# Two of four, full 32-bit down products and a split last store in the last feed-forward part

**Profile.** How to read it: one execution, slowest core, us unless ns; L and a number is a source line. 1 busy time by engine, 2 the same in 40 slices (tenths; PEclk the granted TensorE clock), 3 DMA queues, 4 the chain that set the end, 5 groups by cost and what they waited for, 6 DMA issues and landing times. The chain is left out here.

```text
span 1000.6 us, 18851 instructions
## 1 busy us (share of the span) xinstructions
PE 841.5 (84%) x6846; PEld 710.9 (71%) x6846; DVE 741.7 (74%) x1561; ACT 393.7 (39%) x760; POOL 441.3 (44%) x582
## 2 busy tenths in 40 slices
PE   5789898898668968878889599999999989899963
PEld 4677777775557757667777478788887878788763
DVE  5678887876648635996565578888778677999894
ACT  2333433342343353334333264554345553333320
POOL 3123333322342347777774835665643313333332
PEclk9999999997869979999999877987679879999986
DMA  7000000000000158899986523111110000000001
GB/s 252 2 2 12 12 12 2 12 12 12 12 11 2 44 159 263 267 292 311 307 258 198 172 61 101 49 47 52 48 31 0 0 1 1 1 1 22 22 1 42
DMA packets 58315, 77.69 MB, mean 78 GB/s; under 512 B 9698, under 2 KB 50925, under 8 KB 58232
## 3 DMA queue, kind: packets, MB, share of 16 engines
q1 hardware_dynamic: 30968, 40.92, 13.0%
q0 software_dynamic: 9856, 18.92, 6.6%
q10 hardware_dynamic: 17408, 16.78, 4.9%
HBM read 61.88 MB, written 23.07 MB: 85 GB/s over the span
## 5 line engine op out<-in xcount | busy, mean ns | idle before, releaser
L520 POOL DMA_INDIRECT work<-xnd,rows_at x128 | 133.3, 1041 | 49.6 <-issue 32.6
L940 PE MATMUL ZO<-parts 128*128 128x256 f32 x288 | 88.6, 308 | 25.4 <-DVE parts L1531 7.5
L446 POOL TENSOR_SCALAR_AFFINE_SELECT work<-work 128x256 f32<-128x256 f32 x128 | 52.9, 438 | 121.4 <-ACT work L653 121.4
L437 POOL TENSOR_SCALAR veps<-mv 128x2 f32<-128x2 f32 x64 | 18.7, 293 | 189.6 <-DVE mv L1492 189.3
L1907 DVE TENSOR_TENSOR work<-work,S 64x256 f32<-64x256 f32 x128 | 54.2, 424 | 59.9 <-ACT work L779 55.2
L653 ACT ACTIVATE work<-S 128x768 f32<-128x768 f32 x64 | 51.6, 811 | 95.7 <-PE S L1014 95.7
L941 PE MATMUL ZO<-parts 128*128 128x256 f32 x288 | 82.9, 288 | 0.0
L942 PE MATMUL ZO<-parts 128*128 128x256 f32 x288 | 82.8, 288 | 0.0
L940 PEld LDWEIGHTS ZO<-parts 128*128 128x128 f32 x288 | 56.1, 195 | 33.9 <-issue 13.3
L940 PE MATMUL S<-xr,parts 128*128 128x512 f32 x192 | 79.1, 412 | 0.8 <-issue 0.8
L619 POOL TENSOR_TENSOR parts<-work,parts 128x512 fp32r<-128x512 f32 x32 | 44.1, 1378 | 80.3 <-ACT parts L896 80.3
(11 more groups left out here) (316 smaller groups left out, 2468.9 us busy)
## 6 DMA issues: line engine op xcount, KB each, us to landing
yd<-work ACTq DMA_DIRECT2D x64, 256.0 KB
raw<-in_experts SPq DMA_DIRECT2D x74, 192.0 KB, 3.5
work<-in_experts SPq DMA_DIRECT2D x36, 192.0 KB
lg_all<-in_experts SPq DMA_DIRECT2D x18, 192.0 KB
raw<-in_ffn SPq DMA_DIRECT2D x2, 1536.0 KB, 7.2
xnd<-attn_w SPq DMA_DIRECT2D x8, 256.0 KB, 2.1
shd<-work SPq DMA_DIRECT2D x8, 256.0 KB, 2.3
work<-xnd,rows_at POOLq DMA_INDIRECT x128
```

Source lines behind the costliest of these rows:

```text
L446: last = pool.affine_select(out=diagonal, in_=diagonal, compare_op=ALU.is_ge, fill=0.0, base=0, pattern=[[0, 2], [1, P]], channel_multipli ...
L520: pool.indirect_dma_start(xg[:, i % RING, b, :], None, xnd[:], bass.IndirectOffsetOnAxis(ap=rows_at[:, 2 * i + b:2 * i + b + 1], axis=0), ...
L940: pe.matmul(dst, a(0), b(0), start=start, stop=False, skip_group_check=True)
```

**Timings so far.**

| | us |
|---|---|
| time, median of 3 runs (lowest to highest) | 1043.09 (1038.96 to 1043.93) |
| span of the profiled execution | 1000.6 |
| VectorE busy, 870 to 960 us, summed from nine windows of 10 us | 81.9 |
| TensorE busy, the same windows | 84.8 |
| the six-way comparisons (L2094), 870 to 1001 us | 28.8 in 17 instructions |
| the tally additions (L2108, L2109), the same stretch | 21.9 in 48 instructions |
| the masking (L2110), the same stretch | 23.9 in 24 instructions |

**Computes.**

```python
def _sparsify_2to4(h):
    B, S, I = h.shape
    g = h.reshape(B, S, I // 4, 4)
    a = jnp.abs(g)
    _, idx = jax.lax.top_k(a, 2)
    pos = jnp.arange(4)
    mask = (pos == idx[..., 0:1]) | (pos == idx[..., 1:2])
    return (g * mask.astype(g.dtype)).reshape(B, S, I)
h = jax.nn.silu(jnp.einsum('bsh,hi->bsi', x, w_gate)) * jnp.einsum('bsh,hi->bsi', x, w_up)
h_sparse = _sparsify_2to4(h)
return jnp.einsum('bsi,ih->bsh', h_sparse, w_down)
...
x = x + _layernorm(_L1_ffn_ref(_layernorm(x, axis=-1), L1_ffn_w_gate, L1_ffn_w_up, L1_ffn_w_down), axis=-1)
```

**Modification.** The four magnitudes are ordered in pairs: the larger and the smaller of each pair, and which came first, are computed for the first pair at step 3 of four and for the second at the next step; then one double-width comparison sets the larger of the first pair against the smaller of the second and the smaller of the first against the larger of the second. Their sum, with and without the two "first wins" marks, says for each member whether it is kept. The larger and smaller magnitudes lie where the raw gate and up weights were. The down products take the masked block and the down weights in full 32 bits, four products a step in place of twelve, and the two rounding steps of the hidden block on ScalarE and GpSimd go. The down weights are no longer split; they arrive by a transfer of their own. TensorE runs the down products six steps behind the gate and up products, before five. The statistics of the first half of a unit wait for that half's products alone, and are taken one step later in the next unit. The rows of the last unit are stored in two halves.

```diff
-        c1 = view([P, 1, 512], BF16)
-        c2 = view([P, 2, 512], BF16)
-        c3 = view([P, 3, 512], BF16)
-        tallies = [view([P, 512], BF16) for _ in range(2)]
+        first_wins = view([P, 2, 512], BF16)
+        plus = view([P, 2, 512], BF16)
+        minus = view([P, 2, 512], BF16)
+        across = view([P, 512], BF16)
         rewind()
         view([P, NT, D])
...
         lastw = parts[:, 0:NI * 2 * BW].rearrange("p (n k w) -> p n k w", n=NI, k=2)
-        hsp = parts[:, NI * 2 * BW:].rearrange("p (k j t) -> p k j t", k=2, j=4)
+        ordered = raw[:, :, 0:2 * KC * P]
...
+        down_rows = (raw[:, :, 2 * KC * P:BW], lg_all[:].rearrange("p i e -> p (i e)").rearrange("p (n d) -> p n d", d=D))
...
                     sp.wait_ge(s["f_wl"], NSH + RING)
-                sp.dma_start(raw[:], io["ffn"][half * RING:(half + 1) * RING].rearrange("n p w -> p n w")
-                             ).then_inc(s["w_ffn"], 16)
-            for u in range(NUNIT):
-                sp.wait_ge(s["d_x"], u + 1)
-                sp.dma_start(out[u * 512:(u + 1) * 512, :].rearrange("(n p) d -> p n d", p=P),
-                             x_sb[:, 4 * u:4 * u + 4, :]).then_inc(s["o_out"], 16)
-            sp.wait_ge(s["o_out"], 16 * NUNIT)
+                blocks = io["ffn"][half * RING:(half + 1) * RING].rearrange("n p w -> p n w")
+                sp.dma_start(raw[:, :, 0:2 * KC * P], blocks[:, :, 0:2 * KC * P]).then_inc(s["w_ffn"], 16)
+                sp.dma_start(down_rows[half], blocks[:, :, 2 * KC * P:BW]).then_inc(s["w_down"], 16)
+            stores = [(4 * u, 4) for u in range(NUNIT - 1)] + [(NT - 4, 2), (NT - 2, 2)]
+            for i, (at, n) in enumerate(stores):
+                sp.wait_ge(s["d_x"], i + 1)
+                sp.dma_start(out[at * P:(at + n) * P, :].rearrange("(n p) d -> p n d", p=P),
+                             x_sb[:, at:at + n, :]).then_inc(s["o_out"], 16)
+            sp.wait_ge(s["o_out"], 16 * len(stores))
...
             base += 4 * NB
-            for i in range(STEPS + 4):
-                u, n = divmod(i, NI)
-                if i >= 4:
-
-                    k = i - 4
-                    pool.wait_ge(s["d_hh"], k + 1)
-                    pool.tensor_tensor(hsp[:, 1, k % 4, :], hb[:, k % 8, :], hsp[:, 0, k % 4, :],
-                                       ALU.subtract).then_inc(s["d_hl"], 1)
-                if i == 5:
-                    ln_event(ln_at["out", NB - 1], cp)
-                if i == 6:
-                    ln_event(ln_at["res", NB - 1], cp)
-                if i < STEPS and u and n in (5, 6):
-                    ln_event(base + 2 * (u - 1) + n - 5, cp)
-            for k in range(2):
-                ln_event(base + 2 * (NUNIT - 1) + k, cp)
+            ln_event(ln_at["out", NB - 1], cp)
+            ln_event(ln_at["res", NB - 1], cp)
+            for k in range(2 * NUNIT):
+                ln_event(base + k, cp)
...
                 act.wait_ge(s["w_ffn"], 16 * (n // RING + 1))
-                act.activation(lastw[:, n, 0, :], raw[:, n % RING, :], ACT.Copy).then_inc(s["f_wh"], 1)
+                act.activation(lastw[:, n, 0, 0:2 * KC * P], raw[:, n % RING, 0:2 * KC * P], ACT.Copy
+                               ).then_inc(s["f_wh"], 1)
...
                 act.wait_ge(s["d_h"], i + 1)
-                if i % 4 == 0 and i:
-                    act.wait_ge(s["d_cmp"], i // 4)
+                if i >= 4:
+                    act.wait_ge(s["d_cmp"], (i - 4) // 2 + 1)
                 act.activation(ab[:, i % 4, :], hb[:, i % 8, :], ACT.Abs).then_inc(s["d_abs"], 1)
-            def high_hidden(i):
-                act.wait_ge(s["d_hs"], i + 1)
-                if i >= 4:
-                    act.wait_ge(s["d_dn"], i - 3)
-                act.activation(hsp[:, 0, i % 4, :], hb[:, i % 8, :], ACT.Copy).then_inc(s["d_hh"], 1)
-
             silu(0)
-            for i in range(STEPS + 3):
-                if i < STEPS:
-                    magnitudes(i)
-                if i >= 3 and i % 4 != 3:
-                    high_hidden(i - 3)
+            for i in range(STEPS):
+                magnitudes(i)
                 if i == 2:
                     head_rows_copy(NB)
                 if i + 1 < STEPS:
                     silu(i + 1)
                 if i == 9:
                     final_input_copy(NB - 1)
-                if i >= 3 and i % 4 == 3:
-                    high_hidden(i - 3)
...
                 u, n = divmod(i, NI)
-                pe.wait_ge(s["d_hl"], i + 1)
+                pe.wait_ge(s["d_hs"], i + 1)
                 if i == 0:
+                    pe.wait_ge(s["w_down"], 32)
                     pe.wait_ge(s["c_hv"], NB)
                 if i == NI:
                     pe.wait_ge(s["c_xall"], NB + 1)
                 if n == 0 and u >= 2:
                     pe.wait_ge(s["d_x"], u - 1)
-                rows_down((u + 1) % 2, lambda k: hsp[:, k, n % 4, :], lambda k: lastw[:, n, k, 2 * KC * P:BW],
-                          n == 0, n == NI - 1).then_inc(s["d_dn"], 1)
-
-
-            for i in range(STEPS + 5):
+                for t in range(4):
+                    bank, o = ROWS[2 * ((u + 1) % 2) + t // 2], (t % 2) * D
+                    last = pe.matmul(bank[:, o:o + D], hb[:, i % 8, t * P:(t + 1) * P], down_rows[n // RING][:, n % RING, :],
+                                     start=n == 0 and t % 2 == 0, stop=n == NI - 1, skip_group_check=True)
+                    if n == NI - 1 and t == 1:
+                        last.then_inc(s["d_half"], 1)
+                last.then_inc(s["d_dn"], 1)
+
+
+            for i in range(STEPS + 6):
                 if 2 <= i < STEPS:
                     hidden(i)
                 if i == 2:
@@ -1473,8 +1461,8 @@
                     output_rows(NB)
                 if i == 9:
                     final_input_transposes(NB - 1)
...
                 dve.wait_ge(s["f_wh"], NSH + n + 1)
-                dve.tensor_tensor(lastw[:, n, 1, :], raw[:, n % RING, :], lastw[:, n, 0, :],
-                                  ALU.subtract).then_inc(s["f_wl"], 1)
+                dve.tensor_tensor(lastw[:, n, 1, 0:2 * KC * P], raw[:, n % RING, 0:2 * KC * P],
+                                  lastw[:, n, 0, 0:2 * KC * P], ALU.subtract).then_inc(s["f_wl"], 1)
...
                 if i >= 8:
-                    dve.wait_ge(s["d_hl"], i - 7)
+                    dve.wait_ge(s["d_dn"], i - 7)
                 dve.tensor_tensor(hb[:, i % 8, :], sgl[i % 2], S[2 + i % 2][:], ALU.mult).then_inc(s["d_h"], 1)
-            def compare(dst, j, i):
-
-                dve.wait_ge(s["d_abs"], i - i % 4 + j + 1)
-                return dve.tensor_tensor(dst, ab[:, 0:j, :], bc(ab[:, j:j + 1, :], [P, j, 512]), ALU.is_ge)
-
-
-            c01, c02, c12, c03, c13, c23 = c1[:, 0], c2[:, 0], c2[:, 1], c3[:, 0], c3[:, 1], c3[:, 2]
-            rules = (((c01, c02, ALU.add), (c03, ALU.add), ALU.is_ge, 2.0),
-                     ((c12, c13, ALU.add), (c01, ALU.subtract), ALU.is_ge, 1.0),
-                     ((c23, c02, ALU.subtract), (c12, ALU.subtract), ALU.is_ge, 0.0),
-                     ((c03, c13, ALU.add), (c23, ALU.add), ALU.is_le, 1.0))
+            def order_pair(q, p):
+
+                dve.wait_ge(s["d_abs"], 4 * q + 2 * p + 2)
+                one, two = ab[:, 2 * p, :], ab[:, 2 * p + 1, :]
+                for k, op in ((3 * p, ALU.max), (1 + p, ALU.min)):
+                    dve.tensor_tensor(ordered[:, k, :], one, two, op)
+                dve.tensor_tensor(first_wins[:, p, :], one, two, ALU.is_ge).then_inc(s["d_cmp"], 1)
+
+            def compare_pairs(q):
+
+                dve.wait_ge(s["d_cmp"], 2 * q + 2)
+                ch(dve.tensor_tensor(plus, ordered[:, 0:2, :], ordered[:, 2:4, :], ALU.is_ge))
+                ch(dve.tensor_tensor(across, plus[:, 0, :], plus[:, 1, :], ALU.add))
+
+            def tallies():
+                both = bc(across.unsqueeze(1), [P, 2, 512])
+                dve.tensor_tensor(minus, both, first_wins, ALU.subtract)
+                ch(dve.tensor_tensor(plus, both, first_wins, ALU.add))
+
+            rules = ((plus[:, 0, :], ALU.is_ge, 2.0), (minus[:, 0, :], ALU.is_ge, 1.0),
+                     (minus[:, 1, :], ALU.is_le, 0.0), (plus[:, 1, :], ALU.is_le, 1.0))
             def sparsify(i):
-                (a, b_, op), (c, op2), keep, least = rules[i % 4]
-                tally = tallies[i % 2]
-                if i >= 2:
-                    dve.wait_ge(s["d_hs"], i - 1)
-                ch(dve.tensor_tensor(tally, a, b_, op))
-                ch(dve.tensor_tensor(tally, tally, c, op2))
+                tally, keep, least = rules[i % 4]
                 dve.scalar_tensor_tensor(hb[:, i % 8, :], tally, least, hb[:, i % 8, :],
                                          keep, ALU.mult).then_inc(s["d_hs"], 1)
...
-                if k == 0:
+                if k:
                     dve.wait_ge(s["d_dn"], NI * (u + 1))
+                else:
+                    dve.wait_ge(s["d_half"], u + 1)
```

(42 more changed lines are left out.)

**Forecast.** TensorE was to become the bound at 4.55 us a step. Loop gain of 5 to 6 us less about 3 of waits, tail about 5 plus 2, conversions 1: about 10 us, giving 1033 us, range 1024 to 1042.

**Effect.** The kernel needs nearly the same time, 0.42% less.

The change made the kernel faster by 0.4%: the median is 1039.9 us (1032.01 to 1050.87, 20 runs) against 1043.68 us (1038.64 to 1054.23, 20 runs) of the kernel before, a ratio of 0.9958 with a 95% interval of 0.9937 to 0.9978. By this ratio, which leaves out a few slower executions, that is 4.4 us (the medians of all runs lie 3.8 us apart), where 10 us had been forecast.

What follows compares the result with a forecast made beforehand.

Steps and rivals of the forecast that it cites:

- the bound of the loop: Loop of steps: TensorE needs 4.55 us a step and becomes the bound; 0.2 us less a step, 5 to 6 us over 28.
- the tail: Behind the last product: last down product starts about 5 us earlier; halved statistics wait and last store give about 2 us.
- 3 us of waits: Loop of steps: waits for the first masked block after each group of four give back about 3 us.
- narrower weight conversions: Weight conversions in the last feed-forward part: being narrower, they give 1 us.
- What makes VectorE faster: Loop: fewer additions and no GpSimd subtraction; selection falls from 12.5 to 10.4 us for four steps, VectorE to about 4.2 a step.
- Half statistics and half store: Tail: the halved statistics wait and the halved last store together give about 2 us.
- The way to the other side: Loop: late masks, 4 us in each of eight groups, 32 us, outweigh gains; about 1057 us; slower by over 0.5%: 0.12.

**Why the prediction was right about the bound of the loop and wrong about the tail.**

The forecast was 10 us: 5 to 6 us in the loop of steps less 3 us of waits, about 7 us in the tail and 1 us from narrower weight conversions. Measured were 4.4 us, and the step that failed is the tail; the loop gave more than forecast.

**Main cause of the measured time.** The change gains 7.3 us in 28 steps (the first three of the 32 set aside) and loses 3.5 us behind the last one. The gain comes from the full 32-bit down products, with which the rounding of the masked block goes, and so GpSimd's subtraction, which ran beside VectorE and stretched VectorE's operations. With the old selection put back and the rest of the change kept, the same operations took VectorE 58.7 us in six groups of four steps, before 76.4 us; VectorE no longer set the pace, and the last 20 steps took 4.49 us each, with the whole change 4.57 us and before 4.77 us. The loss comes from the new order of the selection: the last four masks come together 11.9 us after the last product, where the first came after 4.8 us before; TensorE stands idle for 7.60 us, and runs the last sixteen products partly at half its clock. The new selection costs more than it gives: with the old one the last part was 8.5 us shorter, 12.4 us below the kernel before.

**How much of the loop is the subtraction's: open.** With a GpSimd subtraction that nobody needs added to the old selection and the full 32-bit products, the selection took VectorE 70.5 us, and the 28 steps rose from 123.6 to 132.0 us. But 7.6 of these 8.3 us lie in the first eight steps, where TensorE waited 5.8 us for a norm that VectorE finished late (0.8 us without the subtraction); in the last 20 steps TensorE never waited and took 4.53 us each. That the subtraction stretches VectorE is shown; that nothing else of the rounding held the kernel before at 4.77 us is not.

**The bound of the loop: right, its gain mis-sized.** TensorE was forecast to become the bound at 4.55 us a step, and a step without a wait took 4.48 us; four full 32-bit products take about 1.73 us, forecast 1.75. Of the waits for masks, forecast at 3 us, some 2.2 us came. The forecast gain less these waits was 2 to 3 us, and 7.3 us came. The 0.2 us a step came in the last 20 steps (3.9 us); the first eight gave 3.4 us, which the forecast did not treat apart: TensorE waited 3.9 us there before, 2.6 us of it for a norm of VectorE, and 1.0 us after. By estimate 1.7 us of the loop's gain are one set of down products that moved behind it, as these run a step later. This surplus of some 4.7 us over the forecast is luck; without it the miss in the tail would have left no gain.

**What makes VectorE faster: half right.** The prediction let the selection fall from 12.5 to 10.4 us for four steps and put this down to the smaller number of additions as well as to GpSimd. The new selection takes 57.1 us in six groups of four steps, the old one 58.7 us with the rounding gone and 76.4 us with it. So the ordering by pairs saves VectorE hardly anything; the missing rounding saves nearly all, and where the subtraction alone was put back, 11.8 of these 17.7 us returned. The section "Who interferes with whom" of the page "SBUF — State Buffer" of the Trainium skill says that an operation of VectorE with both inputs in SBUF contends with a GpSimd instruction that reads SBUF. The traces agree: a masking takes 0.69 us alone and 1.72 us beside the subtraction, while the product, whose second input is in PSUM, keeps 0.65 to 0.69 us in each of these kernels.

**The tail: wrong.** The claim was that the last down product starts 5 us sooner, since the two rounding stages behind each masked block go, and that the halved statistics wait and the halved last store give 2 us. The two stages did go, but the claim took the masks to be where they were; the last down product ended 22.8 us after the last product and not 18.9 us, so 3.9 us later. The new loop makes the last mask of a group no later (14.4 against 14.9 us after the last product), yet makes the first wait for the whole ordering of its group, and in the last group also for 4.4 us of the third unit's norms, which VectorE does first. Before, the down products of that group ran between the masks; now there are 6.9 us of them (16 at 0.43 us) that cannot start sooner. In the loop the six steps of lag hide this; behind the last step nothing does. With those norms moved behind the last masks the tail fell from 36.3 to 30.5 us, 2.3 us below the kernel before.

**The clock in the tail: not in the prediction.** The sixteen products took 10.10 us. With TensorE kept busy through the wait by products that nobody reads they took 7.17 us, at a granted clock of 1.00, and the tail fell by 2.95 us. The Trainium skill, page "TensorE: Matmul & The Clock Gate", section "What's actually happening", names two states of the clock, and in its words "the default state is throttled, and activity releases the throttle". The trace agrees: 0.50 after the idle stretch, 1.00 again before the products end. This price is no difference from the kernel before by itself, whose TensorE spent 8.5 of its 11.9 busy us in the tail at 0.50 too.

**Half statistics and half store: mis-sized.** The statistics of the last unit start 0.8 us before its last down product has ended, which is the gain of the halved wait. The halved store gained nothing that shows: from the end of the last addition to the end of the span it is 6.4 us with 256 KB and was 6.1 us with 512 KB.

**The way to the other side** was that waits for masks would outweigh the gains, 4 us in each of eight groups. The mechanism is the one that occurred, but at that size in the last group only, with 7.6 us; the waits in the loop were 0.6 to 1.0 us. The 1057 us given for it do not come out of its terms: with 32 us of waits in place of 3 us, the forecast 1033 us become about 1062 us. What the narrower weight conversions gave to the time was not separated; each takes VectorE 0.69 us instead of 0.95 us.

It stays open what the new selection would do with the old rounded down products, since this was not run, and which part of the 1.9 us that the old selection's loop is shorter than the new one's goes beyond TensorE's waits for masks.

**What to carry to other kernels.**

A pipeline that is rearranged for its steady loop has to be read again at its last pass: ask when the first result of the last group comes, not only the last, and which work of earlier groups stands ahead of it on the same engine. An operation on a helper engine can cost more by what it does to its neighbour than by its own wait; compare the durations of the same instruction with and without the neighbour before crediting an algorithm. A mean over a loop can hide one long wait: here a step seemed to go from 4.42 to 4.71 us with the subtraction put back, and 7.6 of the 8.3 us stood in eight of the 28 steps. When TensorE idles ahead of its last products, count most of them at half the clock: here 10.1 us and not 7.2 us.

**What the runs showed of the hardware.**

Six operations of 0.69 us, one of 1.2 us and narrow additions at 0.69 us for double width cost VectorE as much as six comparisons in three wide instructions (0.69, 1.2 and 1.76 us) and eight additions at 0.42 us, so that fewer additions were no saving. GpSimd's subtraction of 128x512 took 1.26 to 1.82 us in the kernel before, with a median of 1.32 us. Beside it a masking took 1.7 us and not 0.69 us and a comparison of 128x512 1.8 us and not 0.69 us; with the subtraction started right behind the mask, it was the additions that took 1.1 to 1.4 us and not 0.42 us. And the clock in the kernel with the norms moved fell to 0.50 at a time when TensorE, idle for 3.04 us before, had just begun to work again.
